# Scores from two float32r parts in half-height tiles, causal mask on TensorE, maxima by tensor_reduce

**Trace summary.** How to read it: one execution, slowest core, us unless ns; L and a number is a source line. 1 busy time by engine, 2 the same in 40 slices (tenths; PEclk the granted TensorE clock), 3 DMA queues, 4 the chain that set the end, 5 groups by cost and what they waited for, 6 DMA issues and landing times. The chain is left out here.

```text
span 461.9 us, 9637 instructions
## 1 busy us (share of the span) xinstructions
PE 395.9 (86%) x2844; PEld 200.2 (43%) x2844; DVE 343.3 (74%) x1360; ACT 292.0 (63%) x606; POOL 206.9 (45%) x395
## 2 busy tenths in 40 slices
PE   2656786999899998999899989998999899989735
PEld 2332422344444554455445544545454445443323
DVE  5667585688898879887988888888888698851122
ACT  1240382677587768776787768785878486757311
POOL 6341243255455545455544644564555335425310
PEclk9985597999999999999999999999999999998985
DMA  3135345235532373327422662256325632100000
GB/s 120 40 103 182 131 139 202 99 104 179 197 116 99 123 243 139 102 94 240 180 92 92 205 221 99 92 180 227 103 82 170 220 106 80 56 3 25 23 1 23
DMA packets 48727, 56.95 MB, mean 123 GB/s; under 512 B 5688, under 2 KB 42552, under 8 KB 48696
## 3 DMA queue, kind: packets, MB, share of 16 engines
q1 hardware_dynamic: 48696, 56.58, 36.4%
HBM read 28.91 MB, written 25.69 MB: 118 GB/s over the span
## 5 line engine op out<-in xcount | busy, mean ns | idle before, releaser
L775 DVE CUSTOM_DVE_ANT_0 sq<-sq,causal 128x512 f32<-128x512 f32 (+3 forms) x512 | 241.2, 512 | 57.4 <-PE sq L444 55.2
L580 ACT ACTIVATE probs<-st 128x384 f32<-128x384 f32 (+1 forms) x384 | 197.3, 530 | 97.7 <-PE st L421 94.5
L421 PE MATMUL st<-q_stack,k_stack 99*128 99x512 bf16 (+3 forms) x512 | 136.8, 309 | 24.4 <-DMA q_stack<-shift_T 13.9
L444 PE MATMUL sq<-k_stack,q_stack 96*128 96x512 bf16 (+3 forms) x512 | 136.6, 311 | 9.7 <-DMA k_stack<-parts 3.7
L421 PEld LDWEIGHTS st<-q_stack,k_stack 99*128 99x128 bf16 x512 | 42.6, 98 | 127.4 <-ACT probs L580 81.1
L459 PE MATMUL po<-probs,v_ones 128*32 128x512 f32 (+3 forms) x1024 | 96.9, 453 | 0.9 <-POOL probs L939 0.9
L939 POOL TENSOR_SCALAR_AFFINE_SELECT probs<-probs 128x512 f32<-128x512 f32 x128 | 77.8, 635 | 44.3 <-PEq L546 44.3
L775 DVE DVE_READ_ACCUMULATOR2_ANT max_row<- 128x1 f32 x512 | 73.3, 143 | 0.0
L444 PEld LDWEIGHTS sq<-k_stack,q_stack 96*128 96x128 bf16 x512 | 45.6, 100 | 35.4 <-DVE max_row L775 14.5
L954 POOL TENSOR_TENSOR parts<-rest,parts 128x512 bf16<-128x512 f32 x32 | 37.0, 1157 | 39.7 <-ACT parts L675 39.7
L918 POOL TENSOR_SCALAR shift<-max_row 128x16 bf16<-128x16 f32 x32 | 8.3, 259 | 67.8 <-PEq L552 67.3
(11 more groups left out here) (90 smaller groups left out, 411.8 us busy)
## 6 DMA issues: line engine op xcount, KB each, us to landing
stacks_dram<-parts SPq DMA_DIRECT2D x30, 384.0 KB, 3.2
q_stack<-stacks_dram SPq DMA_DIRECT2D x30, 384.0 KB
k_stack<-stacks_dram SPq DMA_DIRECT2D x30, 384.0 KB
stacks_dram<-parts SPq DMA_DIRECT2D x30, 256.0 KB, 3.5
stacks_dram<-parts SPq DMA_DIRECT2D x30, 128.0 KB, 3.6
x_in<-in_x_dram SPq DMA_DIRECT2D x8, 256.0 KB, 2.8
x_res<-in_x_dram SPq DMA_DIRECT2D x8, 256.0 KB, 2.7
out_dram<-y SPq DMA_DIRECT2D x8, 256.0 KB, 2.7
```

The source lines that it names most:

```text
L421: last = nc.tensor.matmul(ps[:, at:at + N - kb * P], lhsT=k_stack[0:SHIFTED, pg, h, kb * P:(kb + 1) * P], rhs=q_stack[0:SHIFTED, pg, h, kb ...
L444: last = nc.tensor.matmul(ps[:, at:end], lhsT=q_stack[0:STACK, g, h, qb * P:(qb + 1) * P], rhs=k_stack[0:STACK, g, h, 0:(qb + 1) * P], sta ...
L580: nc.scalar.activation(probs[:, pg % 2, h, lo:hi], st_bank[slot % ST][:, 0:hi - lo], ACT.Exp, scale=SCALE).then_inc(exp_done, 1)
L775: last = nc.vector.tensor_tensor_reduce(out=row, in0=row, in1=causal[:, N - (qb + 1) * P:N], scale=1.0, scalar=LOWEST, op0=ALU.add, op1=AL ...
```

**Timings so far.**

| What | Before |
|---|---|
| median of 3 runs | 465.42 us (465.22 to 466.32) |
| the profiled execution: its span | 461.9 us |
| TensorE (PE) busy | 395.9 us, 86% |
| VectorE (DVE) busy | 343.3 us, 74% |
| ScalarE (ACT) busy | 292.0 us, 63% |
| GpSimd (POOL) busy | 206.9 us, 45% |
| DMA moved | 56.95 MB |

**Reference program.**

```python
scores = (einsum("bhnd,bhmd->bhnm", q_r, k_r) + einsum("bhnd,bhmd->bhnm", q_i, k_i)) / sqrt(hd)
scores = where(causal, scores, -inf)
probs = softmax(scores, axis=-1)
out_r = einsum("bhnm,bhmd->bhnd", probs, v_r)
out_i = einsum("bhnm,bhmd->bhnd", probs, v_i)
```

**Change tried.** q and k are split into two float32r parts (float32 words that TensorE takes in its float32r form) in place of three bf16 parts. Three products of 16 rows (high-high, high-low, low-high) make 48 rows, 51 with the shifts, so that a head lies in 64 rows of the array: even heads in the upper, odd heads in the lower half. The first pass takes the heads in the order 1, 0, 3, 2, so that in each slot its half is the other one than the second pass uses. The causal mask was added by VectorE in the instruction that took the maximum; now TensorE adds it into the bank by two bf16 products of 64 rows in each unit, and VectorE takes the maximum by `tensor_reduce`. The third part's casts and subtractions go. Mask operands are built by GpSimd at the start, and the rows of ones of `k_stack` are loaded by DMA. Two DMAs of three rows in float32 carry the shifts in place of three of one row in bf16.

```diff
-PARTS = 3
-Q_PARTS = (0, 1, 2, 0, 1, 0)
-K_PARTS = (0, 0, 0, 1, 1, 2)
+PARTS = 2
+Q_PARTS = (0, 0, 1)
+K_PARTS = (0, 1, 0)
+TILE = 64
+P1_HEADS = (1, 0, 3, 2)
-P1_BLOCKS = (((3, 0),), ((2, 0),), ((0, 0), (1, P)))
+P1_BLOCKS = (((3, 0),), ((2, 0),), ((1, 0), (0, 2 * P)))
+DIAGONALS = ((3 * P, 1), (2 * P, 1), (P, 2))
...
-        q_stack = sb("q_stack", [P, STEPS, GH, N], BF16)
-        k_stack = sb("k_stack", [P, STEPS, GH, N], BF16)
+        q_stack = sb("q_stack", [P, STEPS, PAIRS, N])
+        k_stack = sb("k_stack", [P, STEPS, PAIRS, N])
...
# second pass, p2_unit
+                    row, p = h % 2 * TILE, h // 2
                     last = nc.tensor.matmul(ps[:, at:at + N - kb * P],
-                                            lhsT=k_stack[0:SHIFTED, pg, h, kb * P:(kb + 1) * P],
-                                            rhs=q_stack[0:SHIFTED, pg, h, kb * P:N], start=True, stop=True)
+                                            lhsT=k_stack[row:row + SHIFTED, pg, p, kb * P:(kb + 1) * P].bitcast(F32R),
+                                            rhs=q_stack[row:row + SHIFTED, pg, p, kb * P:N].bitcast(F32R), start=True, stop=True)
...
# first pass, p1_unit
-                    last = nc.tensor.matmul(ps[:, at:end], lhsT=q_stack[0:STACK, g, h, qb * P:(qb + 1) * P],
-                                            rhs=k_stack[0:STACK, g, h, 0:(qb + 1) * P], start=True, stop=True)
+                    row, p = P1_HEADS[h] % 2 * TILE, P1_HEADS[h] // 2
+                    last = nc.tensor.matmul(ps[:, at:end],
+                                            lhsT=q_stack[row:row + STACK, g, p, qb * P:(qb + 1) * P].bitcast(F32R),
+                                            rhs=k_stack[row:row + STACK, g, p, 0:(qb + 1) * P].bitcast(F32R),
+                                            start=i == 0, stop=False, skip_group_check=True)
...
+                at, n = DIAGONALS[j]
+                blocks = ps[:, at:at + n * P].rearrange("q (b k) -> q b k", k=P)
+                for half in range(2):
+                    last = nc.tensor.matmul(blocks[:, :, half * TILE:(half + 1) * TILE],
+                                            lhsT=mask_rows[row:row + TILE, half, :],
+                                            rhs=mask_keys[row:row + TILE, :].unsqueeze(1).to_broadcast([TILE, n, TILE]),
+                                            start=False, stop=half == 1, skip_group_check=True)
                 last.then_inc(sq_ready, 1)
...
# VectorE, max_unit
-                    last = nc.vector.tensor_tensor_reduce(
-                        out=row, in0=row, in1=causal[:, N - (qb + 1) * P:N], scale=1.0, scalar=LOWEST,
-                        op0=ALU.add, op1=ALU.max, accum_out=max_row[:, g % 2, h, qb:qb + 1])
+                    last = nc.vector.tensor_reduce(max_row[:, g % 2, a, p * TT + qb:p * TT + qb + 1],
+                                                   ps[:, at:at + (qb + 1) * P], AX.X, ALU.max)
...
# ScalarE, removed
-            def mid_part(t, tv, u):
-                i, half = (0 if u[0] == "Q" else 1), int(u[1])
-                act.wait_ge(read[u], tv + 2)
-                nc.scalar.copy(parts[:, i, half, 1, :], rest[:, i, :]).then_inc(mid_done[u], 1)
...
# GpSimd, removed
-            def low_part(t, tv, u):
-                i, half = (0 if u[0] == "Q" else 1), int(u[1])
-                pool.wait_ge(mid_done[u], tv + 2)
-                nc.gpsimd.tensor_tensor(parts[:, i, half, 2, :], rest[:, i, :], parts[:, i, half, 1, :],
-                                        ALU.subtract).then_inc(lo_done[u], 1)
```

More of the change, by code:

```diff
@@ L26 @@
 BF16 = mybir.dt.bfloat16
+F32R = mybir.dt.float32r
 ALU = mybir.AluOpType
 ACT = mybir.ActivationFunctionType
+AX = mybir.AxisListType
 P = 128
@@ L37 @@
 ST, SQ = 2, 3
-PARTS = 3
-Q_PARTS = (0, 1, 2, 0, 1, 0)
-K_PARTS = (0, 0, 0, 1, 1, 2)
-BLOCK_RUNS = ((0, 3), (3, 5), (5, 6))
+PARTS = 2
+Q_PARTS = (0, 0, 1)
+K_PARTS = (0, 1, 0)
 STACK = HD * len(Q_PARTS)
-SHIFTED = STACK + PARTS
+SHIFT_PARTS = 3
+SHIFTED = STACK + SHIFT_PARTS
+TILE = 64
+PAIRS = GH // 2
+P1_HEADS = (1, 0, 3, 2)
 VW = 32
 MASKED = -1.0e30
-LOWEST = -3.0e38
 SCALE = float((HD // 2) ** -0.5)
@@ L104, in sem @@
             return ctx.enter_context(nc.semaphore(name))
-        q_stack = sb("q_stack", [P, STEPS, GH, N], BF16)
-        k_stack = sb("k_stack", [P, STEPS, GH, N], BF16)
+        q_stack = sb("q_stack", [P, STEPS, PAIRS, N])
+        k_stack = sb("k_stack", [P, STEPS, PAIRS, N])
+        ones_rows = sb("ones_rows", [SHIFT_PARTS, N])
         probs = sb("probs", [P, 2, GH, PROB])
         v_ones = sb("v_ones", [P, TT, HEADS, VW])
-        parts = sb("parts", [P, 2, 2, PARTS, N], BF16)
-        rest = sb("rest", [P, 2, N])
+        parts = sb("parts", [P, 2, 2, PARTS, N], F32R)
         x_in = sb("x_in", [P, TT, C])
@@ L151, in build @@
         ident_b = sb("ident_b", [P, P], BF16)
[L152 to L157, removed]
+        mask_rows = sb("mask_rows", [P, 2, P], BF16)
+        mask_keys = sb("mask_keys", [P, TILE], BF16)
+        max_row = sb("max_row", [P, 2, 2, PAIRS * TT])
+        max_rest = sb("max_rest", [P, 2, PAIRS * TT])
+        max_rest2 = sb("max_rest2", [P, 2, PAIRS * TT])
+        shift = sb("shift", [P, 2, 2, SHIFT_PARTS, PAIRS * TT], BF16)
+        shift_T = sb("shift_T", [SHIFT_PARTS * GH * TT, 2, P])
         stats = sb("stats", [P, 2, TT, 6])
@@ L227, in build @@
         s_ones = sem("s_ones")
+        s_masks = sem("s_masks")
+        s_ones_rows = sem("s_ones_rows")
+        s_ones_stack = sem("s_ones_stack")
         s_first_stack = [sem(f"s_first_stack{g}") for g in range(2)]
-        WRITES = 2 * len(BLOCK_RUNS)
+        WRITES = 4
+        LOADS = 2 * 2
+        FIRST_LOADS = 2 * 2 * len(Q_PARTS)
+        SHIFT_LOADS = 2
         def works(b):
@@ L298, in _ @@
             sp.dma_start(w_rest[:, :], weights).then_inc(s_w, 16)
+            sp.wait_ge(s_ones_rows, 1)
+            for a in range(2):
+                sp.dma_start(k_stack[a * TILE + STACK:a * TILE + SHIFTED, :, :, :].rearrange("o g p n -> o (g p) n"),
+                             ones_rows[:, :].unsqueeze(1).to_broadcast([SHIFT_PARTS, STEPS * PAIRS, N])
+                             ).then_inc(s_ones_stack, 16)
             def first_stack(g):
                 for i, (u, stack, which) in enumerate((("Q0", q_stack, Q_PARTS), ("K0", k_stack, K_PARTS))):
-                    for part, done in enumerate((hi_done[u], mid_done[u], lo_done[u])):
+                    for part, done in enumerate((hi_done[u], read[u])):
                         sp.wait_ge(done, 1)
                         for s in range(len(which)):
[L306 to L309, removed]
+                            for a in range(2):
+                                if which[s] == part:
+                                    row, ch = a * TILE + s * HD, (2 * g + a) * HD * PAIRS
+                                    sp.dma_start(stack[row:row + HD, g, :, :],
+                                                 parts[ch:ch + HD * PAIRS, i, 0, part, :].bitcast(F32)
+                                                 ).then_inc(s_first_stack[g], 16)
             def stack_group(t, tv, db, g):
@@ L317, in stack_group @@
                 for i, stack in enumerate((q_stack, k_stack)):
-                    sp.dma_start(stack[0:STACK, g, :, :].rearrange("p h n -> p (h n)"),
-                                 scratch[i, g // 2, :, g % 2].rearrange("s d h n -> s d (h n)")
-                                 ).then_inc(stacked[g], 16)
+                    for a in range(2):
+                        sp.dma_start(stack[a * TILE:a * TILE + STACK, g, :, :].rearrange("r p n -> r (p n)"),
+                                     scratch[i, g // 2, :, g % 2, a].rearrange("s d p n -> s d (p n)")
+                                     ).then_inc(stacked[g], 16)
             def load_shifts(t, tv, g):
@@ L327, in load_shifts @@
                 sp.wait_ge(read[f"MT{g}"], tv + db + 1)
[L328 to L331, removed]
+                n = SHIFT_PARTS * PAIRS * TT
+                for a in range(2):
+                    sp.dma_start(q_stack[a * TILE + STACK:a * TILE + SHIFTED, pg, :, :
+                                         ].rearrange("i p (q n) -> i (p q) n", n=P),
+                                 shift_T[a * n:(a + 1) * n, pg % 2, :]).then_inc(shift_loaded[pg], 16)
             def save_half(t, tv, half):
@@ L336, in save_half @@
                     for g in (2 * half, 2 * half + 1):
-                        sp.wait_ge(stacked[g], 16 * 2 * (tv + 1))
+                        sp.wait_ge(stacked[g], 16 * LOADS * (tv + 1))
                 for i, u in enumerate((f"Q{half}", f"K{half}")):
[L339 to L347, removed]
+                    sp.wait_ge(read[u], tv + 2)
+                    last_part = (Q_PARTS, K_PARTS)[i][2]
+                    words = parts[:, i, half, :, :].bitcast(F32)
+                    pair = words[:, 0:1, :].to_broadcast([P, 2, N]) if i == 0 else words
```

(85 more changed lines are left out.)

15 lines of the change are left out of this document (3 added, 12 removed).

**Outcome.** Run time went up by 29.2%.

| | Before | Changed |
|---|---|---|
| median | 465.87 us (465.22 to 468.07, 4 runs) | 603.16 us (597.68 to 613.55, 4 runs) |
| ratio | | 1.292, 95% interval 1.284 to 1.300 |
| profiled execution: span | 461.9 us | 611.8 us |
| a batch between filling and draining (start of one to start of the next) | 47.70 us | 71.47 us (six batches: 59.11 to 72.40) |

The change made the kernel 29% slower. The profiled execution of the changed kernel took 613.55 us, the longest of its four.

A forecast was written before the change was run, and what follows sets the result against it. The prediction took TensorE, working in order, to bound the kernel through its score products. Pairing minus masks and dearer narrow blocks gains about 3 us a batch, 24 us over eight batches, giving 440 us, between 418 and 485.

The forecast's parts named there:

- the bytes of the stacks stay equal: Stack transfers: the change moves as many bytes as before; no time was set down for them.
- nothing off TensorE sets the pace: VectorE, ScalarE, GpSimd and stack bytes: changes there only free buffers earlier; TensorE, busy 47.1 of 49.0 us, sets the pace.
- The mask products: TensorE, first pass: 96 new products a batch, 5.1 us alone, about half hidden beside the other half-array.
- the price of 0.053 us for one mask: TensorE: cost of one mask product, from eight products of 128 columns that took 0.42 us.
- float32r and the halves: TensorE's score products: float32r costs one bf16-like pass for wide blocks, more for narrow; products in different halves run side by side.
- TensorE's net gain: TensorE, each batch: about 3 us gained of a possible 6.3 us; 24 us over eight batches.
- the prediction's 49.0 us: Time of a steady-state batch before the change, with TensorE busy for 47.1 us of it.
- the most that pairing can give: TensorE's score products, 17.6 us a batch: up to 8.8 us go if the two halves run beside each other.
- VectorE and ScalarE: Off TensorE: dropped accumulator reads save VectorE perhaps 4.6 us a batch; four casts of 612 ns leave ScalarE.
- The way to slower that was named: TensorE: 512-column float32r products at 0.53 us, 6 us more a batch, 495 us; slower in general had chance 0.33.

**Why the prediction was wrong.**

Forecast were 440 us, between 418 and 485; measured were 603.16 us against 465.87 us before.

**The step that failed.** The prediction said that the bytes of the stacks stay equal and that nothing off TensorE sets the pace. The bytes did stay equal, but the loads of the q and k stacks from DRAM got a shape of three parts in place of six, and with it half the bandwidth: 78 GB/s at a DMA share of 0.19, where the kernel before shows 147 GB/s at 0.39. By an estimate from these rates a group's stacks then take 10.1 us of a step of 12 to 13 us; the shifts and the stacks come late, and TensorE idles 5.60 us in a batch. In or right after that wait its clock falls from 2.4 to 1.2 GHz, and it stays there for 7 to 41 us, so that the same 447 products of a batch are busy for 65.87 us in place of 50.82 us (52.84 us in the batch in which the clock was back soonest). **This is the main cause:** with the stack loads reshaped to an outer dimension of 48, and the rest of the change kept, the kernel took 496.63 us, so 107 of the 137 us are gone (114 us between the fastest executions, 597.68 and 484.18), and a batch took 51.40 us in place of 71.47 us. The other way round, the kernel before with nothing but its loads split into three parts took 546.2 us (ratio 1.181). Of the 20.1 us of this batch, 5.0 are idle time (5.60 - 0.58) and 15.05 are longer busy time, at a mean clock of 0.71 in place of 1.00. Why the clock stays low for so long is open.

**Where the clue was.** The number of parts in a load's outer dimension stands in the diff, and the kernel before shows stretches of load with a DMA share of 0.39 and TensorE already waiting for shifts (11.6 us from 55 us on, up to 3.7 us at once). The Trainium skill states the rule by which a DMA is spread ("DMA: Bandwidth & Descriptors", section "Why a DMA increments its semaphore by 16 and not by 1"): the largest number up to 16 that divides both slowest dimensions. The shares 0.19, 0.39 and 1.01 at slowest dimensions of 3, 6 and 48 (the last with the reshaped loads) agree.

**The mask products: the size was nearly right.** Forecast were 2.5 us a batch on TensorE's path, half of the masks' time being hidden; without the masks (and with reshaped loads) a batch took 48.28 us in place of 51.40 us, 3.12 us. A pair of masks did cost about half of the time that it takes, 0.08 of 0.16 us; the price of 0.053 us for one mask, taken from float32 products four abreast, was too low against these 0.08 us. Over the kernel they cost 28 us (496.63 to 468.5 us), or 16 us between the fastest executions.

**float32r and the halves: the second step that failed.** The prediction took 3 us a batch as TensorE's net gain, masks included. With the loads reshaped a batch took 51.40 us against 47.70 us before (the prediction's 49.0 us was the width of its window), 3.7 us more: even without the harm of the loads the kernel would have been slower (496.63 us). Products in different halves do start together, as predicted. But a pair of float32r products of 512 columns holds the next pair back 0.34 us and float32 work 0.43 us, where two bf16 products one after the other took 0.44 us: by itself a float32r product of 512 columns holds the next one in its half back 0.33 us, against 0.22 us for bf16. Without masks the score products took 19.8 us of a batch in place of 21.7 us; the prediction put the most that pairing can give at 8.8 us. And a cost for which the prediction had no term ate the gain: the float32 projections and transposes between the score products, whose code did not change, took 16.4 us of a batch in place of 14.2 us. So the pairing only pays for the dearer products: with both passes in the same half the kernel took 627.19 us. What of the 0.33 us is streaming and what is weight load was not measured by itself.

**VectorE and ScalarE: right to leave out.** With reshaped loads VectorE's busy time of a batch fell from 40.74 to 38.57 us (forecast 4.6 us less): a 512-column `tensor_reduce` takes 679 to 683 ns where the instruction with the mask took 698 ns. Neither engine set the pace: TensorE was busy for 50.82 of 51.40 us.

**The way to slower that was named** (float32r at half a float32 product's cost, 495 us) was not the one that came: a float32r product holds the next back 0.33 us, not 0.53 us. Its price was also misread: eight float32 products, four abreast, took the 1.07 us that it halves, and in the kernel before two float32 products of 512 columns one behind the other hold the next work back 0.86 us, so that half of one is 0.21 us. That the kernel with reshaped loads came out at 496.63 us, near those 495 us, is chance.

**What to carry to other kernels.**

When a change regroups data, read its DMAs' access patterns, not their bytes: a leading dimension of 3 in place of 6 halved the bandwidth and cost 107 us of a 603 us kernel. A transfer of 12 KB that each step needs came late with the loads around it; a queue of its own shortened the waits for it (1.9 us at most in place of 5.5), but the kernel still took 598.47 us, because TensorE then waited for the loads themselves. A short wait of TensorE can cost several times its length when the clock falls in it: in the batch shown 5.0 us of idle time went with 15 us of slower work. And when products change their type or height, price the unchanged products between them too: here they took 2.2 us more of a batch.

**What the runs showed of the hardware.**

- Under paired half-height products the clock stayed at 1.2 GHz for very different times. In the changed kernel it fell eight times between 80 and 485 us, seven times in or within 0.5 us after a wait of 2.6 to 5.3 us and once 1.4 us after one of only 0.50 us, and was back after 7, 14, 17, 20, 24, 34, 38 and 41 us, though TensorE's busy share was 1.00 in most of that time. In the kernel before with its loads split into three parts, where products are 96 to 99 rows high, it was back 3 to 10 us after each fall between 80 and 485 us. The Trainium skill, "TensorE: Matmul & The Clock Gate", section "What's actually happening", says that the slow clock is the default and that activity releases it. The falls in idle time agree; the stays of up to 41 us with a busy TensorE are not explained by it, and no run here shows what ended them.
- With both passes in the same half the clock fell in each batch with no idle time at all: in the 17.40 us from 284.00 us TensorE was busy for 17.40 us at a mean clock of 0.80. It had also stayed at 1.2 GHz from 44 to 171 us, with TensorE busy for all of these 127 us. With the same products in pairs it held 1.00 from 74 to 435 us.
- float32r products of 512, 384 and 256 columns held the next one in their half back 0.34, 0.28 and 0.22 us at full clock: 0.06 us for each 128 columns, about as in bf16 (0.22 us for 512 and 0.17 us for 384 columns), and about 0.1 us more for each product.
- Going between full-height float32 products and half-height score products cost about 0.1 us: the last of a group of float32 products of 128 columns held a score product back 0.20 us, where it held bf16 score products of 96 to 99 rows back 0.11 us. The products with v, 32 columns wide, cost the same as before (10.8 us of a batch).
